# Convolution stage: the work on the finished image is done one or two chunk steps later

### What is the reference?

```python
def _L1_conv_ref(x, weight, alpha_x, alpha_w):
    xq = ste_sign(x, alpha_x)
    wq = ste_sign(weight, alpha_w)
    return dwconv(xq, weight, channels) + dwconv(x, wq, channels)

# layer 1; x is (16, 128, 128, 128)
x = x + _L1_conv_ref(_ln_c(x), L1_conv_weight, L1_conv_alpha_x, L1_conv_alpha_w)
t = _to_tokens(x)
t = t + _L1_ffn_ref(_ln_t(t), L1_ffn_gate_w, L1_ffn_gate_b, L1_ffn_weight1, L1_ffn_weight2)
# in _L1_ffn_ref:
logits = jnp.einsum('bsd,ed->bse', x, gate_w) + gate_b
probs = jax.nn.softmax(logits, axis=1)
vals, idx = jax.lax.top_k(probs.transpose(0, 2, 1), K)
```

### Which lines change?

All lags of the drained pairs behind their statistics become one step longer, except those of the store and the statistics, which stay. The searches for values and positions move one step, the sums of the exponentials two.

```diff
-TURN_LAG, OUT_LAG, LOAD_LAG, FILL_LAG, ROOT_LAG, SCALE_LAG = 3, 4, 3, 5, 6, 2
+TURN_LAG, OUT_LAG, LOAD_LAG, FILL_LAG, ROOT_LAG, SCALE_LAG = 4, 5, 4, 6, 7, 3
...
-                        if drain_live and u in (12, 17, 22, 27):
-                            sum_up((u - 12) // 5)
+                        if drain_live and u in (14, 19, 24, 29):
+                            sum_up((u - 14) // 5)
...
-                        if drain_live and u in (10, 15, 20, 25):
-                            best_of((u - 10) // 5)
                         if drain_live and u in (11, 16, 21, 26):
-                            best_at((u - 11) // 5)
+                            best_of((u - 11) // 5)
+                        if drain_live and u in (12, 17, 22, 27):
+                            best_at((u - 12) // 5)
```

### What does the profiler show before the change?

How to read it: one execution, slowest core, us unless ns; L and a number is a source line. 1 busy time by engine, 2 the same in 40 slices (tenths; PEclk the granted TensorE clock), 3 DMA queues, 4 the chain that set the end, 5 groups by cost and what they waited for, 6 DMA issues and landing times. The chain is left out here.

```text
span 9357.0 us, 229420 instructions
## 1 busy us (share of the span) xinstructions
PE 7658.5 (82%) x63295; PEld 6897.5 (74%) x63295; DVE 7191.4 (77%) x21083; ACT 5119.9 (55%) x14354; POOL 6255.4 (67%) x9120
## 2 busy tenths in 40 slices
PE   7999999989899999989457588888888888277666
PEld 6888888888888888889446577777777777156444
DVE  7999999989889888989714688888888888525222
ACT  4666666678888888888400145555555555200222
POOL 5777777768787777878421578787787788312443
PEclk9999999999999999999756899999999999656666
DMA  2112112133333333333123356556565564232999
GB/s 86 72 72 76 72 72 75 64 89 107 98 106 102 98 107 101 104 105 102 51 85 91 118 152 173 148 161 166 144 165 165 146 173 126 56 99 75 365 402 384
DMA packets 1035522, 1204.81 MB, mean 129 GB/s; under 512 B 125968, under 2 KB 849552, under 8 KB 1001744
## 3 DMA queue, kind: packets, MB, share of 16 engines
q1 hardware_dynamic: 677776, 771.03, 27.6%
q10 hardware_dynamic: 307840, 274.24, 10.0%
q0 software_dynamic: 49152, 151.18, 4.2%
HBM read 777.92 MB, written 417.11 MB: 128 GB/s over the span
## 5 line engine op out<-in xcount | busy, mean ns | idle before, releaser
L1714 PE MATMUL ps_conv<-cv_parts,cv_band 128*128 128x127 f16 (+1 forms) x12288 | 1625.9, 232 | 252.2 <-DMA cv_band<-bands 131.2
L1714 PEld LDWEIGHTS ps_conv<-cv_parts,cv_band 128*128 128x128 bf16 x12288 | 1340.4, 149 | 416.0 <-issue 213.1
L1714 PE MATMUL ps_conv<-cv_signs,cv_band 128*128 128x127 f16 (+1 forms) x12288 | 1618.6, 231 | 0.0
L1714 PEld LDWEIGHTS ps_conv<-cv_signs,cv_band 128*128 128x128 f16 x12288 | 1315.6, 149 | 0.0
L1963 POOL TENSOR_TENSOR cv_norm<-cv_x,cv_mean 128x512 f32<-128x512 f32 x512 | 806.2, 1575 | 423.6 <-DVE cv_parts L1902 359.2
L1848 DVE SCALAR_TENSOR_TENSOR cv_x<-ps_conv,unscale,cv_x 128x128 f32<-128x128 f32 x2048 | 798.0, 458 | 336.1 <-PE ps_conv L1714 333.2
L848 PE MATMUL ps_queries<-ctx,qa_qt 128*128 (+1 forms) x4096 | 834.5, 349 | 205.4 <-ACT qa_qt L903 107.9
L848 PEld LDWEIGHTS ps_queries<-ctx,qa_qt 128*128 128x128 f32 x4096 | 682.1, 196 | 309.4 <-issue 145.4
L889 ACT ACTIVATE qa_qp<-qa_qb,qa_bias,qa_sc 128x128 f32<-128x128 f32 x2048 | 842.0, 491 | 1.3 <-POOL qa_bias L983 1.3
L248 PE MATMUL ps_keys<-wk,ka_x 128*128 128x192 f32 x4096 | 841.8, 328 | 0.0
L309 ACT ACTIVATE ka_kp<-ka_kb,ka_bias,ka_sc 128x128 f32<-128x128 f32 x2048 | 841.1, 484 | 0.0
(11 more groups left out here) (296 smaller groups left out, 20664.9 us busy)
## 6 DMA issues: line engine op xcount, KB each, us to landing
cv_band<-bands SPq DMA_DIRECT2D x4096, 38.2 KB, 2.1
x_wide<-qa_x SPq DMA_DIRECT2D x512, 260.0 KB, 3.8
cv_x<-x_wide ACTq DMA_DIRECT2D x256, 520.0 KB, 4.1
ka_x<-in_x SPq DMA_DIRECT2D x128, 1024.0 KB, 4.6
qa_x<-in_x SPq DMA_DIRECT2D x128, 1024.0 KB, 6.7
x_rows<-cv_x ACTq DMA_DIRECT2D x256, 512.0 KB, 4.3
tc_x<-x_rows SPq DMA_DIRECT2D x512, 256.0 KB, 9.0
out<-tc_o POOLq DMA_DIRECT2D x512, 256.0 KB, 6.2
```

The costliest lines, as they stand in the source:

```text
L1714: last = nc.tensor.matmul(out[:, to], weights.bitcast(BF16) if kind == 0 else weights, moving, start=dy == 1 and step == 0, stop=dy == 2 a ...
```

### How long did it take before?

| | |
|---|---|
| time, median of 3 | 9353.16 us (9338.29 to 9358.85) |
| profiled execution, its time | 9358.66 us |
| profiled execution, its span | 9357.0 us |
| granted TensorE clock, mean | 0.894 of full speed |
| PE busy | 7658.5 us (82%) |
| DVE busy | 7191.4 us (77%) |
| POOL busy | 6255.4 us (67%) |
| ACT busy | 5119.9 us (55%) |

### What happened to the run time?

Run time stayed within half a per cent, up by 0.42%.

The change made the kernel slower: 9394.24 us (median of 6, 9390.51 to 9411.26) against 9359.44 us for the kernel before in the same runs. The ratio of the means is 1.0042, 95% interval 1.0028 to 1.0055, or 39 us; between the medians it is 35 us. The profiled execution of the kernel after has a span of 9392.0 us. The page's mean granted clock is 0.889 of full speed, against 0.894.

The account below looks back on a forecast made before the run. TensorE was taken to set the pace in the convolution, only its idle time being winnable. 45 us (logits' wait) + 15 us (turning) = 60 us gave 9295 us, between 9230 and 9365; band loads' 100.0 us stay.

Parts of the forecast that it names:

- ScalarE's waits would go: ScalarE's waits before scaling (253.2 us, GpSimd's roots) and before the exponentials (202.6 us, VectorE's negated maximum): most of both should go.
- The 45 us of the logits' matmul: TensorE's wait once per image before the logits, behind the blocked exponentials: 45.2 us over 15 images, taken as gone.
- Turning would keep most of its waits and give about 15 us: Of TensorE's remaining 131 us and 35.2 us of "issue" before turning, most stays; about 15 us won.
- The idle time that could be won: TensorE's idle time in the convolution, about 26 us per image, claimed as all that can be won.
- the 166 us window: Profile row taken as one convolution image: about 166 us, with TensorE busy 139.5 us.
- The way to the slower side: VectorE's burst grows some 2 us, remainders come late, the 60 us are not won: 9383 us; chance of slower 0.14.

### Why was the prediction wrong?

The prediction said 9295 us, 60 us faster; the kernel became 35 us slower (9394.24 against 9359.44 us, ratio of the means 1.0042). The main cause is the place of GpSimd's reciprocal root of the row norm (3.2 us, and the wait for its input) in that engine's in-order queue. The root stayed at lag 0 while scaling, turning and eviction moved a step. It now stands in front of the normalised chunk that ScalarE must split before it evicts the first of each four turned pairs. The second turning waits for that eviction, and its distance from the first rose from 5.04 to 8.39 us per image. In the ninth image GpSimd's root ran from 6822.25 for 3.22 us and the normalisation started only at 6825.44. By the Trainium skill, PSUM — Partial Sum Buffer, section "Engine vs sequencer instructions", the queues of ScalarE, VectorE and GpSimd are strictly first in, first out; the trace agrees, as the normalisation started when the root ended. With the root alone moved a step too, the kernel took 9356.79 us, ratio 1.0001 to the kernel before: the whole loss gone. In that run GpSimd also no longer stood waiting for VectorE's deviations (222.8 us down to 20.1). A run that kept this but put the root back in front of that chunk, with everything else one step later, still had 7.50 us between the first two turnings. So about two thirds of the added distance are the long root at that place; the rest goes with that wait or with the other lags, which the runs do not part. With the root replaced by a short multiplication in both kernels the distance rose by 1.2 us instead of 3.4, which says the same. The length of the root is not the whole loss, though: that replacement saved 141 us in the kernel before and 122 us in the changed one. Whether a later root would also make the kernel before faster was not run.

**ScalarE's waits would go: right.** Its wait before scaling fell from 253.2 to 17.1 us, that before the exponentials from 202.6 to 5.0 us.

**The 45 us of the logits' matmul would go with them: wrong, they became 59.6 us.** This is the step that failed first. The wait was put down to the exponentials blocked by the missing maximum, and that was the wait that ended last, but only by little. In the kernel before, the ninth image shows it; ScalarE, GpSimd and VectorE, in time order:

```profile
6886.61 2.29 DVE L1915 FIND_INDEX8 cv_idx<-cv_vals,cv_logits 128x8 uint32<-128x2048 f32 x1
```

```profile
6886.77 1.60 POOL L1963 TENSOR_TENSOR cv_norm<-cv_x,cv_mean 128x512 f32<-128x512 f32 x1 [7.37 <-DVE cv_parts L1902]
6888.45 1.30 POOL L1965 TENSOR_TENSOR cv_norm<-cv_norm,cv_rs 128x512 f32<-128x512 f32 x1
```

```profile
6888.99 2.00 ACT L1793 ACTIVATE cv_logits<-cv_logits,cv_negmax 128x2048 f32<-128x2048 f32 x1 [6.08 <-DVE cv_negmax L1916]
...
6890.99 0.61 ACT L1763 ACTIVATE cv_parts<-cv_norm 128x512 f16<-128x512 f32 x1
```

The split (L1763) in front of the eviction started at 6890.99. Without the exponentials it could have started when the normalised chunk was there, at 6888.45 + 1.30 = 6889.75: 1.2 us earlier, against a wait of the matmul of 3.1 us. Both waits come from one burst on VectorE (second-norm roots, search, statistics, remainder), which stops GpSimd for 7.37 us. In the kernel after, the exponentials are out of the way and the burst still reaches TensorE through GpSimd, with the row root behind it:

```profile
6902.10 3.37 POOL L1979 TENSOR_TENSOR cv_rs<-cv_v,cv_power 128x16 f32<-128x16 f32 x1 [8.80 <-DVE cv_v L1872]
```

```profile
6908.39 0.63 ACT L1763 ACTIVATE cv_parts<-cv_norm 128x512 f16<-128x512 f32 x1 [8.74 <-POOL cv_norm L1965]
```

```profile
6910.55 3.41 PE L1732 MATMUL ps_conv<-cv_xt,cv_wgate 128*128 128x512 f32 x4 [4.04 <-ACT cv_xt L1770]
```

With the row root alone a step later the wait of the logits' matmul was 31.0 us, so about half of the 59.6 us goes with the place of that root. It was 4.9 us over the stage in the three kernels in which the second-norm roots and the search of values stood in different steps (the searches and sums alone moved; everything one more step later; the row root later and the second-norm roots back). In the kernels before and after they share one, because the change moved both together. But a small wait at the logits is not yet a gain: with the searches and sums alone moved, the next turning waited in its place ("issue", 35.2 up to 64.9 us), and the kernel took 9325.85 us, 27 us faster than before.

**Turning would keep most of its waits and give about 15 us: the waits fell by 20 us, and no time was won.** TensorE's three waits before turning (for the eviction, for "issue" and for GpSimd's scaling) summed to 111.2 + 35.2 + 19.4 = 165.8 us before and 138.6 + 2.0 + 5.1 = 145.7 us after. The size was about right, but inside it the wait for the eviction grew by 27.4 us, in fewer and longer pieces. The argument was that turning and eviction move together, and that GpSimd is nearly full. It did not ask what on GpSimd does not move with them. And other waits took the 20 us back and more: the logits' matmul 14.4 us, and the remainders 32.0 us (8.6 to 40.6 us), against 5.5 us less for the band loads and 12.4 us less of "issue" before the convolution. In all TensorE's waits rose by some 8 us over the stage, where 60 us less were forecast. The idle time that could be won was sized rightly, about 26 us per image, though the 166 us window read as an image is shorter than one (172.0 us, of which 25.0 idle).

**The clock was no term of the sum, and most of the loss shows as busy time at a lower clock.** Idle time per image rose by 0.4 us, busy time for the same work from 147.05 to 149.10 us, and the granted clock over 13 images fell from 0.96 to 0.94. The waits are fewer and longer, and behind the long ones the granted clock is lower. Windows of 4 us of the kernel after, around the 4.29 us wait of the ninth image's second turning:

```profile
6826.03:6830.03 4.00, 0.34 (x6) 0.20 (x4) 2.22 (x10) 1.62 (x4) 3.92 (x4) 1.00 0.74 212
6830.03:6834.03 4.00, 3.36 (x31) 3.40 (x32) 1.40 (x1) 2.81 (x8) 3.92 (x4) 0.69 0.90 238
6834.03:6838.03 4.00, 4.00 (x33) 2.79 (x32) 3.57 (x16) 1.45 (x3) 3.35 (x3) 0.88 0.39 107
```

TensorE is idle for nearly all of the first, and is then granted 0.69 and 0.88 of full speed, a mixture of 1.2 and 2.4 GHz. In the kernel before, the wait at this place was 0.92 us and the stretch ran at 1.00. By the Trainium skill, TensorE: Matmul & The Clock Gate, section "HAM oscillation — how this bites in real kernels", a long gap in TensorE's work puts the next matmuls on half clock, and a kernel pays that each time the gap recurs; the trace agrees, with 0.95 over this stretch of the ninth image.

**The way to the slower side was named, but the place was wrong.** The prediction gave 9383 us for the case that VectorE's searches on steps with statistics, and one on the step of the second-norm roots, make its burst longer. TensorE's wait for the remainders did rise, from 8.6 to 40.6 us over the stage. But with the searches moved alone it was 18.0 us and the kernel became faster, so they are not what costs the time. With the row root later it was 35.8 us, and 15.3 us once the second-norm roots were put back too, so most of that rise goes with the later step of those roots. And two searches shared a step with the second-norm roots already before (steps 15 and 25, now 16 and 26), so the change did not add that clash.

**What the change could have given.** With the row root one step later and the second-norm roots of the next image back at their old steps, the changed kernel took 9281.38 us, ratio 0.9925: 72 us faster than the kernel before, more than the 60 us that were forecast, and by another way. The largest piece is 4.3 us per image between turnings 12 and 13, measured against the kernel with the row root alone later. The second-norm roots left the step of the search of values, but that is not enough: with the searches alone moved they were apart too, and the distance was 15.56 us, not 11.27. They also came a step earlier against the turnings, and beside GpSimd's row root instead of its 128x512 operations their first group took 6.7 instead of 9.7 us.

**What stays open.** With the root replaced by a short multiplication in both kernels, the changed one was still slower, 9271.78 against 9212.7 us, where equal times were expected. Part of the cost of the later lags thus needs no long root. In those two traces it stands at turnings 1 to 2 (5.03 to 6.24 us) and 13 to 14 (4.91 to 6.72 us), and what makes it was not isolated. The second-norm roots were put back only together with the later root; each one's share alone in the changed kernel is not known. What their earlier step and what their shorter time gave is not parted either.

### What carries over to other kernels?

A wait in an in-order queue is worth only its distance to the next wait that would end there; before counting it as gained, look up when the other inputs of the work behind it were ready. When a group of stages is shifted, list what each engine does that is not shifted (here the row root at lag 0) and what is shifted together (here the second-norm roots and the search): the order in each queue changes for the first, and a clash of the second stays. And add up TensorE's waits by their length as well as their sum: few long ones cost clock on top.

### What did the runs show of the hardware?

- A 128x16 power on GpSimd took 3.2 us. It is 128 instructions; replaced by a multiplication of the same tile, the kernel before fell by 141 us (9353.31 to 9212.7 us), 1.1 us each, although TensorE sets the pace.
- VectorE's instructions on 128x64 elements for the second-norm roots (lines 1894 to 1896) took 0.22 to 0.23 us while GpSimd stood idle or ran the power, and 0.96 to 1.6 us while it ran an operation with two inputs and 128x512 elements. These are the kernel before and the changed one with the row root later, with and without the second-norm roots back. Why they wait was not tested.
- After a wait of 4.04 us, four matmuls of 512 columns (L1732) took 3.41 us. With the clock at 1.00 they take 1.94 us, as in the row below from the kernel with the second-norm roots put back.

```profile
6845.06 1.94 PE L1732 MATMUL ps_conv<-cv_xt,cv_wgate 128*128 128x512 f32 x4
```
